# Depthwise 7x7 convolution and edge-guided blur, 16 images: the next batch's taps worked out inside the last pair, outer-tap table in two parts

### What is the reference?

```python
# x: (16, 64, 256, 256) float32; _gn: group norm over pairs of channels (32 groups)
# layer 0, on v = _gn(x)
pooled = mean(v, axis=(2, 3))
weights = sigmoid(gelu(pooled @ w1 + b1) @ w2 + b2).reshape(b * c, 1, 7, 7)
x = x + depthwise_conv7x7(reflect_pad(v, 3), weights)
# layer 1, on v = _gn(x)
gx, gy = sobel_x(v), sobel_y(v)
edge = (gx ** 2 + gy ** 2).mean(axis=1)          # over all 64 channels
edge = (edge - edge.min()) / (edge.max() + 1e-6) # per image
sigma = 0.6 + 0.6 * edge
g = normalised exp(-offs ** 2 / (2 * sigma ** 2)) # 7 weights per pixel
x = x + vertical_blur(horizontal_blur(v, g), g)
```

### What was edited?

The streamed batch's statistics move from DVE (`bn_stats`) to ACT (two accumulating activations per channel, shifted by the row's first value, and a copy of that value). The sums over channels, the variances and the network's first layer run inside the last pair, the network's end right behind it; seam gradients, seam sums and maps come after the taps, at the start of the next round. The outer taps' table is written by `write_beyond` in channels 0 to 15 first, and 16 to 63 behind them, half of each on SP's queue and half on ACT's; the second pair's loads wait for the rest. The maximum and minimum over partitions go through two matmuls and a reduction on DVE in place of POOL's all-reduce. POOL adds the first channel's row pairs ahead of the maps. In every pair the moments' chain stands ahead of the second split of the blurred image, and the next pair's first halo is sent and fetched earlier; the next batch's first pair is loaded, split and given its halo in the last pair.

```diff
+        EARLY = 16
...
+        def write_beyond(eng, t, c0, c1, done, groups):
+
+            for g in groups:
+                part = stack_parts[g]
+                for e, row in enumerate(beyond_rows[t]):
...
+                    eng.dma_start(dst, src).then_inc(done, 16)
...
+            def enter(k):
+
                 write_table(k)
                 for u in range(2):
                     load_taps(k * PAIRS, u, u)
-                    fetch_halo(k * PAIRS, u)
-                write_beyond(k)
+                write_beyond(sp, 0, 0, EARLY, beyond_early[0], range(3))
+                for s in beyond_early:
+                    alone(sp.wait_ge(s, BEYOND * (k + 1)), "sp")
                 for u in range(2):
                     load_beyond_taps(k * PAIRS, u, u)
 
             def batch(k, front, back, stream):
+                if back:
+                    if front:
+                        alone(sp.wait_ge(streamed, C * (k + 1)), "sp")
+                    for h in range(2):
+                        gather_seam(k - 1, h)
+                if front:
+                    enter(k)
                 if stream:
-                    if front and (not isinstance(k, int) or k > 0):
+                    alone(sp.wait_ge(xs, XS * (k + 1)), "sp")
+                    if not isinstance(k, int) or k > 0:
                         alone(sp.wait_ge(seam_low, k), "sp")
                     for j in range(2):
                         load_stream(C + C * k + j, k + 1, j, j)
+                if front:
+                    write_beyond(sp, 0, EARLY, C, beyond_rest[0], range(3))
...
                     if stream and ahead:
                         load_stream(2 * n + C + 2, k + 1, i * 2 + 2, 0)
+                    if front and not behind:
+                        for s in beyond_rest:
+                            alone(sp.wait_ge(s, BEYOND * (k + 1)), "sp")
...
+                    if follow:
+                        send_halo(n + 1, 0)
                     if front and ahead:
                         load_taps(n + 1, i * 2 + 3, 1)
                         load_beyond_taps(n + 1, i * 2 + 3, 1)
-                        send_halo(n + 1, 0)
+                    if follow:
+                        fetch_halo(n + 1, 0)
                     if back:
                         store(n - PAIRS, k - 1, i, 0)
-                    if front and ahead:
-                        fetch_halo(n + 1, 0)
+                    if follow:
                         send_halo(n + 1, 1)
...
-                    pool.wait_ge(maps, MAPS * k)
-                    if front:
-                        alone(pool.wait_ge(xs, XS * (k + 1)), "pool")
-                    weighted_sums(k * C - C, 0, 0, first=True)
+                    pool.wait_ge(gathered, PAD * (C * (k - 1) + 1))
+                    for d in range(1, PAD + 1):
+                        pair_sums(k * C - C, 0, 0, d, first=True)
+                    alone(pool.wait_ge(maps, MAPS * k), "pool")
+                    for d in range(1, PAD + 1):
+                        weigh_sums(k * C - C, d)
+                if front:
...
-                    alone(pool.wait_ge(maps, MAPS * k + 8), "pool")
-                    pool.partition_all_reduce(extreme_all[:, :], extreme[:, :], P, RMAX).then_inc(maps_all, 1)
...
+                nc.scalar.activation(junk[:, :, :], rows, ACT.Identity, scale=-1.0, bias=rows[:, 0, 0:1],
+                                     accum_out=x_stats[:, bass.ds(c, 1), 1]).then_inc(stream_sum, 1)
+                nc.scalar.activation(x_stats[:, bass.ds(c, 1), 0], rows[:, 0, 0:1], ACT.Copy).then_inc(stream_sum, 1)
+                alone(act.wait_ge(stream_sum, 2 * (s - C) + 2), "act")
+                nc.scalar.activation(junk[:, :, :], rows, ACT.Square, scale=-1.0, bias=rows[:, 0, 0:1],
+                                     accum_out=x_stats[:, bass.ds(c, 1), 2]).then_inc(streamed, 1)
...
                     if back:
                         copy_centre(b, i, 0)
+                    if front and not behind:
+                        write_beyond(act, 1, EARLY, C, beyond_rest[1], range(3))
+                    if stream:
+                        measure_stream(n, i, 0, 4 * n)
+                    if stream and not ahead:
+                        measure_stream(n, i, 1, 4 * n)
                     if front:
-                        sum_x1(n, i, 0)
+                        sum_x1(n, i, 0, seen + one)
                     if back:
                         round_blurred(b)
                     if front and behind:
                         square(m - 2, i - 1)
+                    if stream and ahead:
+                        measure_stream(n, i, 1, 4 * n + 1)
                     if back:
                         copy_centre(b + 1, i, 1)
                     if front:
...
+                if back:
+                    round_seam(k - 1)
+                if front:
+                    alone(act.wait_ge(table_in, 32 * (k + 1)), "act")
+                    write_beyond(act, 1, 0, EARLY, beyond_early[1], range(1))
+                if back:
+                    square_seam(k - 1)
+                if front:
+                    write_beyond(act, 1, 0, EARLY, beyond_early[1], range(1, 3))
+                if back:
+                    for d in range(1, PAD + 1):
+                        if d == 1:
+                            alone(act.wait_ge(maps, MAPS * (k - 1) + 18), "act")
+                        nc.scalar.activation(gauss[:, d], map_u, ACT.Exp, scale=-float(d * d)).then_inc(maps_exp, 1)
                 if front:
...
+                if back:
+                    seam_gradients(k - 1)
+                    seam_sums(k - 1)
+                    extremes(k - 1)
+
                 def body(n, i, behind, ahead):
                     m, b = 2 * n, 2 * n - C
+                    enter = stream and not ahead
                     if front:
                         convolve(n, 0)
                         if behind:
                             sobel(m - 2, 0, n)
+                        if enter:
+                            x_means(k + 1, b if back else None)
                         convolve(n, 1)
-                    if back:
-                        vertical(b)
+                    if enter:
+                        x_columns(k + 1)
+                    if back:
...
                 if stream:
-                    x_means(k + 1)
+                    hidden(k + 1, back)
                 if front:
                     sobel(m, 0, (k + 1) * PAIRS)
                 if stream:
-                    x_variances(k + 1)
+                    tap_values(k + 1)
                 if front:
                     sobel(m + 1, 1, (k + 1) * PAIRS)
-                    seam_gradients(k)
                 if stream:
-                    mlp(k + 1)
-                if front:
-                    seam_sums(k)
-
-            def x_means(k):
...
+                if back:
+                    split_seam(k - 1)
+                    add_edges(k * C - 1)
+                    weights_map(k - 1)
...
-                    if stream:
-                        measure_stream(n, i * 2, 0)
+                    if enter:
+                        row_means(k + 1, x)
                     if back:
                         split_blurred(b)
                         rebuild(b, i, 0)
                     if front and behind:
                         add_edges(m - 2)
+                    if enter:
+                        group_stats(k + 1, x)
                     if back:
                         centre(b + 1)
                         add_pairs(b + 1, 1)
-                    if stream:
-                        measure_stream(n, i * 2 + 1, 1)
+                    if enter:
+                        columns(k + 1, x)
                     if back:
                         add_pairs(b + 1, 2)
                         weigh(b, 1)
...
                         weigh(b, 2)
                         gather(b, i, 0, 2)
-                        split_blurred(b + 1)
                     if front:
                         moments_chain(n, i)
                     if back:
+                        split_blurred(b + 1)
                         weigh(b, 3)
                         gather(b, i, 0, 3)
...
-                if stream:
-                    statistics(k + 1, XS * (k + 1))
                 if front:
                     add_edges((k + 1) * C - 2)
-                    add_edges((k + 1) * C - 1)
-                    split_seam(k)
                 if stream:
-                    enter(k + 1, XS * (k + 1))
-                if front:
-                    weights_map(k)
-
-            def enter(k, x):
```

More of the change, by code:

```diff
@@ L128, in build @@
         table_in = sem("table_in")
-        beyond_in = [sem(f"beyond_in{j}") for j in range(4)]
+        beyond_early = [sem(f"beyond_early{t}") for t in range(HALVES)]
+        beyond_rest = [sem(f"beyond_rest{t}") for t in range(HALVES)]
         stored = [sem(f"stored{u}") for u in range(2)]
@@ L135, in build @@
         streamed = sem("streamed")
```

(183 more changed lines are left out.)

215 lines of the change are left out of this document (106 added, 109 removed).

### Where does the old version spend its time?

One profiled execution on the slowest core, in us unless ns is written; L12 is line 12 of the kernel. 1 busy time (PEld: TensorE's weight loads), 2 busy tenths in 40 slices (PEclk: granted clock), 3 DMA queues, 4 the chain that ended last, 5 costly groups with the idle time before them and its releaser, 6 DMA issues. The chain is left out here.

```text
span 13764.8 us, 261615 instructions
## 1 busy us (share of the span) xinstructions
PE 11583.2 (84%) x55136; PEld 9545.2 (69%) x55136; DVE 11644.5 (85%) x18775; ACT 5882.2 (43%) x10913; POOL 9025.3 (66%) x9767
## 2 busy tenths in 40 slices
PE   4779889797997979799797988979799797979955
PEld 3657767676776767677676776767677676767744
DVE  3249889797997979899797988979799797979978
ACT  2334444343443434444343444444344443444411
POOL 1127667576776757577575766767577675757766
PEclk8889999898998989999898999989899898989976
DMA  6556566566666666566666656666566666665600
GB/s 185 164 152 184 164 190 186 162 186 169 181 179 171 185 166 186 165 186 185 165 186 167 185 154 193 185 170 185 163 184 176 177 183 166 185 168 158 162 29 29
DMA packets 3172525, 2311.13 MB, mean 168 GB/s; under 512 B 136784, under 2 KB 2911952, under 8 KB 3172304
## 3 DMA queue, kind: packets, MB, share of 16 engines
q1 hardware_dynamic: 3172432, 2310.29, 60.5%
HBM read 2010.04 MB, written 427.66 MB: 177 GB/s over the span
## 5 line engine op out<-in xcount | busy, mean ns | idle before, releaser
L701 PE MATMUL ps_conv<-x_parts,taps 128*128 128x512 f32 x21504 | 5382.7, 406 | 615.7 <-ACT images L580 531.8
L701 PEld LDWEIGHTS ps_conv<-x_parts,taps 128*128 128x128 f32 x21504 | 4113.8, 193 | 1677.9 <-issue 547.0
L424 POOL TENSOR_TENSOR pair_sum<-images 128x512 f32 (+1 forms) x3072 | 3210.2, 1059 | 1609.6 <-DVE ps_b L829 1183.5
L428 POOL TENSOR_TENSOR pair_sum<-pair_sum,gauss 128x512 f32<-128x512 f32 x3072 | 3942.0, 1291 | 42.7
L688 PE MATMUL ps_edge<-y_parts,band 128*128 128x512 f32 x10400 | 2738.8, 411 | 442.7 <-issue 212.3
L676 PE MATMUL ps_blur<-b_parts,band 128*128 128x512 f32 x6144 | 2524.7, 411 | 358.2 <-DVE b_parts L833 342.9
L688 PEld LDWEIGHTS ps_edge<-y_parts,band 128*128 128x128 f32 x10400 | 1937.4, 194 | 884.5 <-issue 420.9
L829 DVE TENSOR_TENSOR ps_b<-ps_b,pair_sum 128x512 f32<-128x512 f32 x3072 | 2136.8, 696 | 228.9 <-POOL pair_sum L428 154.9
L844 DVE TENSOR_TENSOR ps_blur<-ps_blur,gauss 128x512 f32<-128x512 f32 x3072 | 2074.7, 689 | 193.3 <-PE ps_blur L678 192.4
L543 ACT ACTIVATE junk<-ps_conv,shift 128x512 f32<-128x512 f32 x1024 | 706.5, 690 | 3167.9 <-PE ps_conv L706 3167.1
L677 PE MATMUL ps_blur<-b_parts,band 128*128 128x256 f32 x6144 | 1765.3, 287 | 0.0
(11 more groups left out here) (124 smaller groups left out, 10715.9 us busy)
## 6 DMA issues: line engine op xcount, KB each, us to landing
taps<-tap_table SPq DMA_DIRECT2D x1024, 896.0 KB, 7.5
x_raw<-in_x SPq DMA_DIRECT2D x1024, 256.0 KB, 3.5
out<-result SPq DMA_DIRECT2D x1024, 256.0 KB, 2.9
halo<-halo_rows SPq DMA_DIRECT2D x1024, 170.0 KB
tap_beyond<-tap_table SPq DMA_DIRECT2D x576, 224.0 KB, 5.0
taps<-tap_beyond SPq DMA_DIRECT2D x1024, 126.0 KB
x_stream<-in_x SPq DMA_DIRECT2D x496, 256.0 KB, 3.5
seam<-in_x SPq DMA_DIRECT2D x496, 256.0 KB, 5.4
```

What stands on the lines that cost most here:

```text
L424: pool.tensor_tensor(pair_sum[:, d - 1], slot(i, u, -d), slot(i, u, d), ALU.add).then_inc(sums, 1)
L428: pool.tensor_tensor(pair_sum[:, d - 1], pair_sum[:, d - 1], gauss[:, d], ALU.mult).then_inc(weighted, 1)
L701: nc.tensor.matmul(ps_conv[:, u], taps[:, u, tp * K + d], x_parts[:, u, xp, :, d:d + W], start=(j == 0 and d == 0), stop=False)
```

### What were the times without the change?

| what | before |
|---|---|
| time, median of 3 | 13753.86 us |
| profiled execution: its time, its span | 13766.94 us, 13764.8 us |
| busy PE, DVE, POOL, ACT | 84%, 85%, 66%, 43% |
| 11530 to 12300 us (one batch): PE, DVE, POOL, ACT busy | 694.35, 711.97, 555.58, 359.80 of 770 us; granted clock 0.97 |
| 12300 to 12400 us (between two batches): the same | 43.10, 43.47, 32.56, 19.37 of 100 us; granted clock 0.64 |
| PE at L706 waiting for taps<-tap_beyond | 451.1 us in 16 waits |
| POOL's `partition_all_reduce` (L502), idle before it | 592.9 us, 16 times |
| DVE waiting for POOL's all-reduce | 133.9 us in 16 waits |
| ACT's sum of a channel (L543), mean | 690 ns |
| first matmuls of the next two pairs | 12395.08, 12418.18 us |

### What happened to the run time?

The kernel needs nearly the same time, 0.34% less.

The changed kernel takes 13694.99 us (median of 6 runs, 13693.11 to 13699.40) beside 13743.92 us for the kernel before in the same comparison: ratio 0.9966, 95% interval 0.9953 to 0.9979. That is 49 us, where 454 us had been forecast. The profiled span went from 13764.8 us to 13697.6 us.

The account below looks back on a forecast made before the run. The prediction took one serial chain between batches, not an engine, as the bound; 28 us x 15 = 420 us, plus about 40 us at the start and before the last batch, led to 13300 us, range 13060 to 13560.

Parts of the forecast that it names:

- The step that failed: In running pairs, the moments ahead of the split and the halo sent earlier may give or cost a few tenths; counted zero.
- The rival that was named: ACT's second measurement delays centre copy, DVE and POOL by 1 us or more in 480 running pairs; near 13800 us; slower 0.06.
- The net of a seam: Between two batches, the chain was to get 28 us shorter, at 15 seams, 420 us in all.
- The maps' start: In the seam, the maps were to start near 12322 instead of 12346.84, some 25 us sooner.
- The stall for outer taps: In the seam, the convolution's last matmul stood 27.78 us; only a quarter of the table would be needed first.
- the other 48 channels' issue on ACT: Inside the first pair, this issue and the table itself were to keep the seam's gain from being more.
- The first part of the outer taps' table: In the seam, a quarter of the table, split over two queues, was to take 7 to 14 us.
- the 40 us put at the start and before the last batch: Outside the 15 seams with both sides, about 40 us more was to be gained at these two places.
- ACT's busy time: In running pairs, ACT was to gain about 3.8 us of work a pair, being idle long enough for it.
- the forecast that DVE, with two statistics fewer, would give nothing back: In running pairs, DVE loses two statistics of about 0.69 us but already waits 0.66 us for PE; no gain.

### Why was the prediction wrong?

**The main cause.** The seams (the stretches between two batches) got shorter as forecast, but the changed order of two DVE steps made every running pair (one step over two channels) longer, as two small DVE operations then stood longer beside POOL's instructions. With the split of the second blurred image put back ahead of the moments' chain, and nothing else undone, the kernel took 13217.30 us, 0.9676 of the time before on the same chip, where the whole change had 0.9966; a running pair fell from 23.68 to 22.63 us. The same order put alone into the kernel before made that 1.0312 times as long and its pair 23.67 instead of 22.94 us. A ratio of 0.9676 on the 13743.92 us before is 13298 us, where 13300 had been forecast: without this one step the sum came out, though not each of its terms, as told below, so that it came so close is in part luck.

**The step that failed** is the one on the running pairs: that the moments ahead of the split, and the halo sent earlier, "may give or cost a few tenths each; I count zero". The order costs 1.05 us a pair in the changed kernel (22.63 to 23.68); with the old order its pair is on the mean 0.30 us shorter than before the change (22.94 to 22.63). The net, 0.75 us in 29 middle pairs of each round, with 3.7 us in the last pair and 1.5 us in the first, is 26.7 us a round against 30.1 us of seam.

**What the runs showed in its place.** Two small DVE operations of the moments' chain and the bias that follows from it, `minus_var` (one column, both inputs in SBUF) and `y_bias` (two columns, SBUF to SBUF), do not take their 0.2 us when POOL has an instruction in flight: they end when it ends. In the middle 14 rounds of every trace, none of them that began with a POOL instruction in flight ended ahead of it. In the pair read in the kernel before, `minus_var` began 0.66 us into POOL's product, since the split stood ahead of it; after, it began 0.16 us into it, took 1.15 us instead of 0.64, and pushed the split and `y_bias` back, the latter behind one more POOL instruction (1.09 us instead of 0.63). With POOL's product cut to 2 of 512 columns, which leaves most of a weighting out, the changed order ran at 21.93 us a pair and the old order at 22.23 (a single run each). So with POOL's product out of the way the order is a small gain; with it, a loss.

The Trainium skill, "SBUF — State Buffer", section "Who interferes with whom", says that a DVE instruction with two SBUF inputs contends with a GpSimd instruction that reads SBUF, that one in a 2-port mode contends with GpSimd too, and that whoever issues first holds the shared pair of ports for its whole instruction while the other blocks. The traces agree: long cases of both operations end within 60 ns of a POOL instruction's end, the split, whose one input lies in PSUM, takes 0.68 us with POOL busy beside it, and `var_eps`, one column with one tensor input, took 0.15 us inside a POOL product of 1.27 us. By that rule the blocked time hangs on POOL's instruction and not on the size of DVE's, as the 1.15 us for one column here. Whether `y_bias`, which has one tensor input, runs in a 2-port mode no run here shows.

**The rival that was named** had the running pairs lose what the seams give, near 13800 us, through ACT's added measurements. It put the loss at 1 us or more a pair; 0.75 us came, and that this is near is coincidence, for the cause was another: with those measurements kept and only the order put back a pair took 22.63 us, less than before, and the round of the last batch, which measures nothing, lost nearly as much (22.99 to 23.69 us).

**What held.** The net of a seam was put at 28 us; it gave 30.1, or 25 with the first and last pair's longer steps taken off. The maps' start came 25.7 us sooner (28.1 us behind the last pair instead of 53.8), forecast some 25. The stall for outer taps went from 451.1 us in 16 waits to 25.2 us in 14. That the other 48 channels' issue on ACT would limit the first pair also showed: ACT stood 16.03 us, DVE 5.96 us behind it, and PE 14.40 us until DVE's split.

**Sizes that were off, but did not decide.** The first part of the outer taps' table took SP 15.60 us to issue, where 7 to 14 had been put; other work covered it. Its 18 transfers took 0.87 us each with 16 channels, where the 36 of the kernel before took 0.78 us each with 64: with a quarter of the channels an issue was no cheaper, and SP's time fell because it issued half as many. Of the 40 us put at the start and before the last batch, 20.5 came by the traces: the first `y_bias` starts 12.8 us sooner, and the stretch behind the last one is 7.7 us shorter. ACT's busy time grew by 3.3 us a pair (1572 us in 480 pairs), where 3.8 had been put.

**What stays open.** The 0.30 us a pair is not a shorter pair but fewer slow ones. Of the 406 middle pairs of rounds 1 to 14, 228 took under 22.8 us in the kernel before and 395 with the old order put back into the changed kernel, and the medians are 22.66 and 22.62 us. That fits the forecast that DVE, with two statistics fewer, would give nothing back. In the round of the last batch, which measures nothing, 15 of 29 middle pairs took longer than 22.8 us in both, so the earlier halo alone does not make them rare. Why pairs scatter was not tested, and the 22.94 us are of one execution: the profiled one took 13766.94 us, while on the chip of the four runs the kernel before took 13666.46.

### What carries over to other kernels?

Before a small DVE operation is moved earlier, look at what POOL runs at that moment: if the operation's end coincides with the end of a POOL instruction, as here, it may not finish sooner, and the work that filled the wait is then behind it. Here it paid to put work that POOL did not hold, the split of 0.68 us, into that gap. Count a change in the pair by its number of repetitions: 0.75 us in 29 pairs of a round undid most of 30 us at its seam.

### What did the runs show that had not been expected?

- An operation on one column took 1.25 us beside POOL's product, six times the 0.21 us that it took beside the shortened one. No wait is listed for it in the profile; it shows as duration, and only the two ends side by side tell.
- One change in DVE's order, by an operation of 0.68 us, was worth 3.1% of the whole kernel (ratio 1.0312), and its sign turned when POOL's product was cut.
- A small operation is not held for being small: `var_eps`, on one column, took 0.15 us inside a POOL product of 1.27 us, where `minus_var`, also on one column but with two SBUF inputs, never ended ahead of a POOL instruction that ran when it began.
- Issuing 15 DMAs of 48 channels from ACT's queue took 15.98 us, about 1.07 us each, with ACT idle for nearly all of it; six of 16 channels, issued a little earlier in the same seam, took 4.42 us, 0.74 us each.
